# A two-layer vision tower on one core: fp32 products regrouped by contraction rows, VectorE work reordered, and products on resident tiles added in TensorE's waits

**Profile.** How to read it: one execution, slowest core, us unless ns; L and a number is a source line. 1 busy time by engine, 2 the same in 40 slices (tenths; PEclk the granted TensorE clock), 3 DMA queues, 4 the chain that set the end, 5 groups by cost and what they waited for, 6 DMA issues and landing times.

```text
span 562.7 us, 8707 instructions
## 1 busy us (share of the span) xinstructions
PE 506.5 (90%) x3058; PEld 440.1 (78%) x3058; DVE 349.2 (62%) x834; ACT 229.4 (41%) x488; POOL 179.7 (32%) x161
## 2 busy tenths in 40 slices
PE   8699868959999999999999669999897788999996
PEld 6698768945796796696697659887675778999995
DVE  1665768492554553563662386699995766666665
ACT  0347481221451451452341115894761255253432
POOL 1403103720415525434434002488662200031300
PEclk9999997988999999999999959999897799999999
DMA  8750000662776577577663314000110200000001
GB/s 323 252 216 1 2 1 22 229 208 93 241 284 228 186 302 256 161 300 271 209 217 104 101 34 155 1 2 2 27 53 0 79 0 1 1 1 1 1 1 65
DMA packets 20972, 65.11 MB, mean 116 GB/s; under 512 B 5504, under 2 KB 13072, under 8 KB 17984
## 3 DMA queue, kind: packets, MB, share of 16 engines
q1 hardware_dynamic: 18864, 60.30, 30.2%
q0 software_dynamic: 2064, 4.24, 2.0%
HBM read 56.74 MB, written 7.79 MB: 115 GB/s over the span
## 4 chain that ended last, share of the span: by engine, by line
PE 69%; DVE 17%; ACT 5%; DMA 4%; issue 3%; SPq 1%; DVEq 0%; POOLq 0%; ACTq 0%
PE psum L760 13%; PE psum L538 10%; PE psum L816 9%; PE psum L778 5%; PE psum L777 5%; PE psum L1226 4%; PE psum L555 3%; PE psum L1241 2%; PE psum L1008 2%; DMA stage<-wa 2%; PE psum L1258 2%; PE psum L1283 2%; DVE AT L2242 2%; PE psum L1069 2%; PE psum L562 2%
## 5 line engine op out<-in xcount | busy, mean ns | idle before, releaser
L909 DVE TENSOR_SCALAR a0t<-psum 128x256 f32<-128x256 f32 (+1 forms) x84 | 40.4, 481 | 67.8 <-PE psum L778 27.9
L816 PE MATMUL psum<-w0d,a0h 128*128 128x192 f32 x408 | 71.8, 333 | 2.8 <-DVE a0h L916 2.8
L816 PEld LDWEIGHTS psum<-w0d,a0h 128*128 128x128 f32 x408 | 67.7, 194 | 3.5 <-DVE a0h L916 3.5
L866 POOL TENSOR_TENSOR w0l<-stage,w0h 128x768 fp32r<-128x768 f32 x18 | 33.4, 1855 | 83.7 <-DMA homes<-YO,XR 30.7
L538 PE MATMUL psum<-X,w1h 128*128 128x384 f32 x144 | 49.6, 345 | 1.7 <-DVE a1hf L693 1.7
L1648 POOL DMA_INDIRECT homes<-YO,XR x25 | 24.2, 967 | 63.9 <-DVE YO L957 61.9
L633 ACT ACTIVATE a1s<-psum 128x384 f32<-128x384 f32 x36 | 17.6, 491 | 52.3 <-PE psum L538 52.2
L884 ACT ACTIVATE psum<-psum 128x384 f32<-128x384 f32 x18 | 8.6, 476 | 72.5 <-PE psum L778 72.5
L538 PE MATMUL psum<-X,w1t 128*128 128x384 f32 x144 | 37.3, 339 | 0.0
L693 DVE TENSOR_TENSOR a1hf<-psum,a1s 128x384 f32<-128x384 f32 x36 | 20.0, 557 | 27.5 <-ACT a1s L633 27.3
L555 PE MATMUL psum<-d,a1hh 128*128 128x384 f32 x108 | 32.0, 355 | 3.2 <-DVE a1hl L657 1.9
(11 more groups left out here) (294 smaller groups left out, 1309.0 us busy)
## 6 DMA issues: line engine op xcount, KB each, us to landing
stage<-moe0w SPq DMA_DIRECT2D x19, 1536.0 KB, 7.8
w0d<-moe0d SPq DMA_DIRECT2D x19, 576.0 KB, 5.8
stage<-moe1w SPq DMA_DIRECT2D x4, 1056.0 KB, 5.2
marked_rows<-zero SPq DMA_DIRECT2D x3, 868.5 KB, 13.2
patch<-patches SPq DMA_DIRECT2D x3, 768.0 KB, 8.8
G<-homes SPq DMA_DIRECT2D x6, 288.0 KB, 4.4
XR<-marked_rows SPq DMA_DIRECT2D x8, 192.0 KB, 5.4
patch<-patches SPq DMA_DIRECT2D x3, 384.0 KB, 5.6
```

The costliest lines, as they stand in the source:

```text
L816: last = nc.tensor.matmul(dst, h, W0[par]["down"][:, fc, :], start=(fc == these[0]), stop=(fc == these[-1]))
L866: engine.tensor_tensor(w["l"][:, mat, :], src, w["h"][:, mat, :].bitcast(F32), ALU.subtract).then_inc(done, 1)
L909: nc.vector.tensor_scalar(A0["t"][fc % 2][:, 0:width], bank[2 + fc % 2][:, 0:width], LIMIT, -LIMIT, ALU.min, ALU.max).then_inc(S0["clip_re ...
```

**Starting point.**

| | us |
|---|---|
| median of three runs | 563.86 (563.68 to 564.96) |
| the profiled execution, its own time | 564.51 |
| its span | 562.7 |
| TensorE busy | 506.5 (90%) |
| VectorE busy | 349.2 (62%) |
| ScalarE busy | 229.4 (41%) |
| GpSimd busy | 179.7 (32%) |
| TensorE in the chain that ended last | 69% of the span |

**Task.**

```python
h = tok(x, W, b)                                   # patches @ W.T + b
h = h + attn0(layernorm(h), W_q, W_k, W_v)         # softmax attention within an image
h = h + moe0(layernorm(h), ...)                    # 8 experts of width 768, the best 2, and a shared one
h = h + attn1(layernorm(h), ...)                   # linear attention with cumulative sums and gates
h = h + moe1(layernorm(h), ...)                    # 3 experts of width 384, the best 2, and a shared one

# an expert of moe0
gate = jnp.minimum(xf @ W1, LIMIT)
up = jnp.clip(xf @ W3, -LIMIT, LIMIT)
return jax.nn.silu(gate) * up @ W2
```

**Patch.**

- In the small works, each half of the columns did, for gate and then for up, a product over 128 contraction rows and one over 64. Now the two products over 128 rows stand side by side, and the two over 64; the second half begins with 64.
- VectorE subtracts the low part of work 2's weights (`e_split_low`) after the places of the works, the routing weights and the first three sums of the shared expert, no longer before them.
- VectorE's copy of the last work's result (`e_copy(dve, WORKS)`) comes after one column block of the tail instead of after three.
- A new function `keep` runs fp32r products of 256 columns on the resident tile `WAh`, into a PSUM bank from which nobody reads them: 26 before the first transposes (once the first weights are split), 24 before the first rows of the works, 12 before and 18 after the first transposes of the second layer.

```diff
@@ e_rows_gate_up
                 cols = slice(half * LH, (half + 1) * LH)
-                for mat in range(2):
-                    dst = bank[2 * mat + half][:, 0:LH]
-                    nc.tensor.matmul(dst, XL[:, 0:WT], w[:, 2 * mat, cols], start=True, stop=False)
-                    last = nc.tensor.matmul(dst, XL[0:64, WT:2 * WT], w[0:64, 2 * mat + 1, cols], start=False,
-                                            stop=True)
+                for i, rows in enumerate(((P, 64), (64, P))[half]):
+                    two = int(rows == 64)
+                    for mat in range(2):
+                        last = nc.tensor.matmul(bank[2 * mat + half][:, 0:LH], XL[0:rows, two * WT:(two + 1) * WT],
+                                                w[0:rows, 2 * mat + two, cols], start=(i == 0), stop=(i == 1))
                 last.then_inc(S0["gu_ready"], 1)
@@ TensorE
+            def keep(at, n):
+
+                for _ in range(n):
+                    nc.tensor.matmul(bank[at][:, 0:256], WAh[:, 0:P], WAh[:, 0:256], start=True, stop=True)
...
             embed(3, (6,))
+            pe.wait_ge(split_hi, 1)
+            keep(7, 26)
             transposes(0, 0)
...
             e_gate_up(pe, 2 * FC0, 0, 0, 2, range(AHEAD))
+            keep(7, 24)
             e_rows(pe, 1)
...
+            keep(2, 12)
             transposes(2, 0)
+            keep(2, 18)
             pe.wait_ge(split_lo, 4)
@@ VectorE
             e_dve(dve, FC0, 1, CHW, None, {1: wide_parts, 2: lone_parts, 3: experts})
-            e_split_low(nc.vector, dve, 2)
             places()
             prior()
             share(sc, E0, comb[:], True)
             weights()
             for t0, t1, at in SHARED_ADD[0:3]:
                 e_acc(dve, t0, t1, at, t1)
+            e_split_low(nc.vector, dve, 2)
             e_dve(dve, 2 * FC0, 0, CHW, 3, these=range(AHEAD))
...
-            e_dve(dve, TAIL_U, 0, CHW, downs(WORKS - 1), these=range(AHEAD, FC0 - 1))
+            e_dve(dve, TAIL_U, 0, CHW, downs(WORKS - 1), these=range(AHEAD, AHEAD + 1))
             e_copy(dve, WORKS)
-            e_dve(dve, TAIL_U, 0, CHW, None, these=range(FC0 - 1, FC0))
+            e_dve(dve, TAIL_U, 0, CHW, None, these=range(AHEAD + 1, FC0))
```

**Predicted.** The prediction took TensorE to bound the kernel from about 131 to 309 us; its terms, 9.5 + 4.5 + 4.5 + 2.5 + 1 = 22 us off, gave about 542 us, range 535 to 551.

**Outcome.** The edit saved 4.0% of the run time.

The kernel takes 541.99 us (median of four executions, 537.9 to 543.48) against 563.77 us before: a ratio of 0.9598, with a 95% interval from 0.9543 to 0.9654. The profiled execution took 537.9 us, the fastest of the four; its span is 536.1 us.

The account below looks back on a forecast made before the run.

Parts of the forecast that it names:

- Grouping by contraction rows: Small works: each change between 128 and 64 contraction rows costs 0.19 us; six fewer in nine works give 9.5 us.
- slower end that the prediction named: Small works and waits: 0.19 us belongs to the 64-row product and added products outlast waits; about 567 us, slower 0.03.
- other condition: In TensorE's waits: the 80 added products run at half clock, 18 us in all, and outlast their waits.
- VectorE's order around 124 us: Around 124 us: with places and sums ahead of the weight split, row transposes start earlier, giving 2.5 us.
- The last copy ahead: End of the works: the last copy stood at 314.41 us, its product ended at 309.4; about 4.5 us goes.
- Clock in the waits, at the start and around 120 us: TensorE's added products keep up the clock: perhaps 1 us in the first stretch, 2 us around 124 us.
- Clock at the start of the second layer: Twenty products after the gathered rows took 6.60 us at low clock, 3.60 us later; products put in front give 2.5 us.

**Why the prediction was right, and which of its terms was not.**

The prediction said 542 us, as the sum of five terms, and 541.99 us was measured. The main cause is the order of the fp32 products in the small works: with that alone the kernel took 552.6 us instead of 563.7, half of the whole gain. The order of VectorE's work gives about 6 us more (546.8 us with both), the products added in TensorE's waits the rest.

**Grouping by contraction rows (said: 9.5 us; measured: 11.1 us by the medians, where the interval is 8 to 14.5, and about 10 by the traces).** The prediction took the 0.19 us by which a 384-column product exceeded twice a 192-column one for the price of each change between 128 and 64 contraction rows, and let six of eight changes go in each of nine works. A work went from 6.53 to 5.55 us and the transposes behind it from 0.58 to 0.44 us, and nine times 1.12 us are 10.1 us. The cause is shown and not only fitting: with the old order kept and every product run over 128 rows the kernel took 552.1 us, products started every 0.645 us and the loads of the stationary tile ran ahead, so the reloading does not cost the time. Nor does the 64-row product as such: 5.55 us are eight times 0.645 and twice 0.19 us. That also removes the slower end that the prediction named, a price of the 64-row product itself. Its other condition, added products at half clock that outlast their waits, did not come about either: the groups of 26, 24, 12 and 18 took 3.40, 3.03, 1.72 and 2.40 us, and behind each of them TensorE still waited, from 0.21 to 1.62 us. The 567 us given for that end follow from no sum of the prediction's terms. The row to read is the load's idle time: 0.55 us ahead of every product but the first of a work before, and twice in a work after. The Trainium skill says in "TensorEngine Tiling (Array Packing)", Key Properties, that changing the tiling mode drains TensorE. If 128 and 64 contraction rows are two such modes, which no run here shows by itself, this trace agrees, with 0.84 us for a product where the row count changes and 0.65 us where it does not.

Next to nothing took the gain back: with the grouping alone it was 9.7 us less from the first small product to the first gathered sum (181.5 and 191.2 us). From the first small work to the end of the works TensorE waited once, 1.1 us ahead of the first wide work, before and after alike, so the shorter works showed almost in full.

**VectorE's order around 124 us (said: 2.5 us; about 3 us by the traces).** Before, the row transposes waited 5.37 us for a sum that VectorE did behind the weight split, and the six products behind them (the prediction took their twelve records for twelve products; its 1.95 us at the full clock are right) waited for VectorE again. With the sums first, the transposes wait for the rows from HBM. With grouping and order, and no added products, it is 8.0 instead of 9.2 us from the start of the shared expert's last block to the transposes (116.12 to 124.10, and 115.31 to 124.48), and 1.85 us less from the transposes to the first small product (124.10 to 128.42, against 124.48 to 130.65).

**The last copy ahead (said: 4.5 us; measured: about 4 us).** The last work's product ended at 309.73 us before and its rows were back at 321.89; with the copy behind one column block these are 298.09 and 306.25 us: 8.16 instead of 12.16 us. Its size was taken from the rows right: the copy stood 4.7 us behind its product.

**Clock in the waits, at the start and around 120 us (said: 1 and 2 us; 1.7 to 2.4 and about 2.6 us in the traces).** Without the added products TensorE stood idle 4.48 us ahead of the first transposes and ran at 0.59 of the full clock from 25.5 to 32.0 us; with them it was 1.42 us and 1.00, and the first projections began at 30.15 instead of 32.57 us (31.82 in the kernel before). At 124 us the wait for the rows, 4.20 us long, left the next six products 4.05 us instead of 2.12, and the first small work 6.21 instead of 5.57 us. Together with the thirty late products they are worth 4.8 us by the medians of the run without any of them and of the first runs of the kernel after (546.79 and 541.99 us), 7.0 us by the second runs of the kernel after (539.82 us, on another occasion). The fifty early products by themselves, with the thirty late ones left out, come to 7.6 us (539.15 us, on that occasion too). The clock falls in other places as well, and not alike from one execution to the next, so this sum is known to some 2 us only. From 80 to 88 us, for one, it was at 1.00 in one profile of the kernel after, and 0.77 and 0.80 in the two halves of that stretch in another. Behind the first head product of the second layer, where no product was added, the three profiles with the fifty early products took 196.1, 197.6 and 197.9 us, and before, with the grouping alone, and with grouping and order it was 199.4 to 199.5 us; no term of the prediction covers this, and why the clock fell less there stays open.

**Clock at the start of the second layer (said: 2.5 us; measured: nothing that the runs can tell).** This term missed. The reading of the row was right: twenty products took 6.60 us at the low clock before and 3.80 us after, 2.8 us less. But the end of these products was not all that the next step waited for. With the rows out earlier, GpSimd began its rotation product at 312.93 us, in the middle of VectorE's sums of the third block, which then took 3.66 us instead of 2.18; TensorE waited 1.97 us for VectorE ahead of its second row of projections. From the first gathered sum to the first head product it was 40.6 us both with and without the thirty products (42.2 us in a second profile with them), and the kernel took 539.8 and 539.2 us. Even undelayed sums would have left VectorE the bound: 2.18 us from 311.76 us on and the 1.02 us of its next operation end at about 315.0 us, an estimate, so some 1.5 of the 2.8 us could have come. The step that failed is that the stretch was priced by the engine that was slow in it, without asking what its faster end sets off on the others. The Trainium skill says in "SBUF — State Buffer", section "SBUF: two separate sides", that VectorE with two operands in SBUF and GpSimd reading SBUF exclude each other at a shared port for a whole instruction. The traces agree: the last two of the six sums took 1.16 and 1.14 us where 0.42 is usual, each ended 0.22 us after one of GpSimd's products, and where the two did not meet neither happened. Nor is it any work of GpSimd that holds up any work of VectorE: without the thirty products the same GpSimd products fell on VectorE operations with one operand in PSUM, which took their usual 0.56 and 0.55 us. That the port is what they share was not tested by itself.

By the traces the terms come to about 21.4 us (10.1, 3, 4, 1.7 beside the kernel before, 2.6, and nothing). The sum came out near the median since the miss of 2.5 us was made up by small amounts by which the grouping, VectorE's order and the two early clock terms were counted low. That it met the median within 0.1 us is luck: the kernel's own executions lie from 537.9 to 543.5 us.

**What to carry to other kernels.**

Read the idle time of the stationary load: where it waits ahead of each product, the load does not run under the product before it, and an order that keeps the row count the same for a stretch, or full rows throughout (the run here counted 64 rows twice; zeros in the spare rows of one operand, which no run here tried, would keep the sum right), gives that time back if TensorE is the bound. Products added in a wait pay where the wait lets the clock fall and where TensorE is what the next step waits for; at both early places here they did, at the third they only moved the wait to VectorE. In an in-order engine, put what another engine waits for ahead of what only keeps the engine busy, and take the worth of it from the stretch between the product's end and its use.

**What was not expected of the hardware.**

Running 128 rows instead of 64 costs a fp32 product nothing here (0.645 us for 384 columns either way, once the row count stays the same): eight products took 5.16 us at 128 rows and 5.55 us with four of 64 and two changes between them, so the half-empty product saves nothing.

Two VectorE sums of 0.42 us with two operands in SBUF took 1.16 and 1.14 us while GpSimd products of two SBUF operands ran, and GpSimd's two products took 2.28 us instead of 1.96. VectorE operations with one operand in PSUM ran beside the same products undelayed.
